# The long branch's second half product: per sequence and inside the If of its middle product

## Chip, cores and metric

One Trainium2 chip, one of its cores. The metric is the device time of one execution in microseconds (us): the median of three runs before, 114.1 us. Durations and the order of work come from one further, profiled execution.

## What is computed

32 sequences of 128 tokens by 128 features, float32. Each sequence goes through one of three small networks (layer 0) and then through one of eight experts (layer 1). Both layers end in a residual sum and a normalization.

```python
# layer 0; condition c[b] is 0, 1 or 2 for each sequence
out_nr  = gelu(x @ w1_nr  + b1_nr)  @ w2_nr  + b2_nr      # c == 0, short
out_tsr = gelu(x @ w1_tsr + b1_tsr) @ w2_tsr + b2_tsr     # c == 1, short
h   = gelu(x @ w1_sr + b1_sr)       # c == 2, the long branch: 256 wide
h   = gelu(h @ w2_sr + b2_sr)       # the middle product, 256 -> 128
out_sr = h @ w3_sr + b3_sr
y = layernorm(x + out) * gamma + beta
# layer 1; expert e[b] is 0..7
h = gelu(y @ Wi[e] + bi[e])         # 128 -> 512
o = h @ Wo[e] + bo[e]               # 512 -> 128
out = layernorm(o + y) * g[e] + be[e]
```

The inputs are fixed. In groups of four, the conditions of the 32 sequences are 0200, 0001, 2212, 0221, 1100, 1102, 1122, 0111: nine are long, five of them in groups 3 to 7.

## The kernel before

The work goes in eight groups n of four sequences (G = 4). Five engines each have a program written out by hand, and semaphores tie them. Groups 0 to 2 of layer 0 are done in a prologue. Then the main loop, g = 0 to 7, does layer 1 for group g (sequences i = 4g to 4g+3) and, woven in, layer 0 for group n = g+3 as long as n < 8. So the stages g = 0 to 4 hold both layers, and g = 5 to 7 layer 1 alone.

TensorE's pieces, each with its line:

- `first_product(n)`, L355: four products with each sequence's own first weights, into `p_lo`. For a long sequence that is the first half of the 256 features.
- `high_product(n)`, L363: one product of 128x512 over the whole group with the second half of the long branch's first weights, into `p_hi`, whether a sequence is long or not.
- `mid_product(n, c)`, L373 and L374: for each of the four sequences an `If_eq` on its condition register; where it is long, two products that overwrite its part of `p_lo`. It waits first for both halves' gelus (`lo_ready`, `hi_ready`).
- `last_product(n)`, L381: four products into `p_last`.
- `transpose_x(n)`, L345, and `transpose_n(n)`, L390: four transposes each into `p_t`, of the input and of the normalized output of layer 0.
- `hidden(i)`, L399: layer 1's first product of one sequence, four products of 128x128 into `p_hid[i % 2]`. It waits until the gelus of sequence i-2 have read that buffer (`hidT_ready`).
- `output(i)`, L412: layer 1's second product, four accumulating products; the first two wait for two gelus of the sequence, the last two for all four.

One product of 128x128 in float32 is two records each of PE and PEld, a transpose one. `load_values` (L162) reads four condition or expert numbers into registers; TensorE does it twice at the head of each stage, and once where n >= 8.

Before, TensorE's order in a stage g <= 4 is: hidden(i+1), first_product, output(i), high_product, [g = 0: transpose_n(1)], hidden(i+2), transpose_x(n+1) (g <= 3), output(i+1), mid_product, hidden(i+3), transpose_n(n-1), output(i+2), last_product, hidden(i+4), output(i+3).

ScalarE's (ACT) order is: the four gelus of sequence i+1 (`gelu_hidden`, L526), `gelu_lo` (L503) and `gelu_hi` (L507), each one instruction of 128x512, [g = 0: `copy_x1T(1)`], gelus of i+2, `copy_xT(n+1)` (L499), `gelu_fin(n)` (L515, four of 128x128), gelus of i+3, `copy_x1T(n-1)` (L520), gelus of i+4. `gelu_fin` waits for `mid_passed`, which the first product of hidden(i+3) raises.

VectorE (DVE), after last_product(n): `add_branch` (L592), statistics (L597), `add_expert` (L618) for the pair of which output(i+3) is the second, the means and variances (L602), the pair's own statistics (L623, L628), `finish_pair` (L632, L639), then `norm0` (L611), which writes `n_tok`. transpose_n(n) in the next stage waits for its last instruction. `finish_pair` has a `load_values` of its own. GpSimd (POOL) does the inverse deviations and the bias and residual sums. SyncE (SP) issues the loads and stores.

Where the order changes and what each instruction waits for can be read in the functions:

Of the kernel before, what the change touches and what calls it, by code (L numbers as in the profile page):

```python
# [16 lines left out]
def conditional_then_expert_layers(nc, x, indices, w0, rows0, cols0_dram, wi, wo, b_hid_dram, rows1, out):  # L17
# [17 lines left out]
    with ExitStack() as ctx:  # L35
# [301 lines left out]
        def _(pe):  # L337
# [22 lines left out]
            def high_product(n):  # L360
                if n >= 2:
                    pe.wait_ge(hi_ready, n if n > 2 else 1)
                nc.tensor.matmul(flat(at_hi[n][:]), w_in[:, 3, :], flat(xT[:, n % 2]), start=True, stop=True).then_inc(hi_done, 1)  # L363
# [29 lines left out]
            def hidden(i, after_mid=False):  # L393
# [11 lines left out]
            def output(i, e):  # L405
# [3 lines left out]
                for k in range(KI):  # L409
                    if k % 2 == 0:  # L410
                        pe.wait_ge(hidT_ready, KI * i + k + 2)
                    mm = nc.tensor.matmul(out_at, hidT[:, i % 2, k, :], flat(wo_sb[:, bass.ds(e, 1), k, :]),  # L412
                                          start=(k == 0), stop=(k == KI - 1))
                mm.then_inc(o_done, 1)
# [36 lines left out]
            for g in range(NG):  # L451
# [5 lines left out]
                hidden(i + 1)  # L457
                if n < NG:
                    first_product(n)
                if g == 0:  # L460
                    pe.wait_ge(wo_loaded, 16)
                output(i, ex[0])
                if n < NG:
                    high_product(n)
                if g == 0:
                    pe.wait_ge(x1T_copied, 1)
                    transpose_n(1)
                hidden(i + 2)
                if n + 1 < NG:
                    pe.wait_ge(x1T_copied, n - 1)  # L470
                    transpose_x(n + 1)
                output(i + 1, ex[1])
                if n < NG:
                    mid_product(n, c)
                hidden(i + 3, after_mid=n < NG)
                if n - 1 < NG:
# [5 lines left out]
                output(i + 2, ex[2])  # L482
                if n < NG:
                    last_product(n, br)
                if i + G < N:
                    hidden(i + G)
# [3 lines left out]
        def _(act):  # L490
# [58 lines left out]
            for g in range(NG):  # L549
                n = g + LEAD  # L550
                i = g * G
                gelu_hidden(i + 1, ex[1])
                if n < NG:
                    gelu_lo(n)
                    gelu_hi(n)
                if g == 0:
                    copy_x1T(1)
                gelu_hidden(i + 2, ex[2])
                if n + 1 < NG:
                    copy_xT(n + 1)  # L560
# [188 lines left out]
```

## Time and profile before

| what | us |
|---|---|
| median of three runs | 114.1 |
| lowest, highest | 114.02, 117.1 |
| the profiled execution: its time | 114.24 |
| the profiled execution: its span | 112.4 |
| TensorE busy in it | 97.4 |
| VectorE, ScalarE, GpSimd busy in it | 69.9, 66.5, 65.6 |

The span runs from the first to the last instruction of the core; what lies around it is 1.8 us. The profiled execution's own time is 0.1 us above the median, so differences worked out within it can be added to either. A matmul's listed duration contains its filling and draining; the chain of work shows the step from one group of products to the next.

### The profile page before, as it was taken

Reading aid. Unit: us, or ns where it says so; the run is one execution under the profiler, and the core shown is the slowest. Engines: PE = TensorE matmul, PEld = TensorE weight load, DVE = VectorE, ACT = ScalarE, POOL = GpSimd, SP = SyncE. Lnnn points to the kernel's source line nnn. Section 1 sums busy time; section 2 is a strip of 40 time slices with the busy share of each in tenths; the row PEclk is TensorE's granted clock in tenths of the full one; section 3 lists DMA queues with packets and bytes.
Section 4 is the critical chain, followed back from the end, with each engine's and each line's share of the span. In section 5 each row is a group of like instructions: output and inputs, shape, how many; then the busy total and the mean of one; then the engine's idle time right before and its main releaser. Section 6 shows DMA issues by size and latency. Waiting matters only on the chain.

```text
span 112.4 us, 3186 instructions
## 1 busy us (share of the span) xinstructions
PE 97.4 (87%) x768; PEld 90.6 (81%) x768; DVE 69.9 (62%) x269; ACT 66.5 (59%) x194; POOL 65.6 (58%) x134
## 2 busy tenths in 40 slices
PE   4999995289999999999999999998999899999200
PEld 4677694189799989998999899988998899999100
DVE  2060068993640985788477946885679758576672
ACT  2366963137659478866876578576775675756000
POOL 3008909599919199959693969197239818333220
PEclk9999999967999999999999999999999999999985
DMA  3999999998977216673346334533545430030311
GB/s 76 272 310 325 378 415 330 306 367 287 309 198 236 98 51 177 213 214 98 91 121 173 93 95 123 163 96 99 153 127 155 133 99 0 1 92 6 93 47 50
DMA packets 17589, 18.73 MB, mean 167 GB/s; under 512 B 1570, under 2 KB 12834, under 8 KB 17442
## 3 DMA queue, kind: packets, MB, share of 16 engines
q1 hardware_dynamic: 17280, 18.24, 52.8%
q10 hardware_dynamic: 290, 0.27, 1.0%
q8 instruction: 8, 0.13, 0.5%
q14 instruction: 11, 0.09, 0.3%
HBM read 16.40 MB, written 2.10 MB: 165 GB/s over the span
## 4 chain that ended last, share of the span: by engine, by line
PE 73%; DVE 8%; issue 5%; DMA 4%; ACT 3%; POOL 2%; DVEq 1%; SPq 1%; POOLq 0%; ACTq 0%
PE p_hid L399 23%; PE p_out L412 21%; PE p_hi L363 5%; PE p_lo L355 5%; PE p_last L381 5%; DMA tok<-in_x_dram 4%; PE p_t L390 3%; PE p_t L345 3%; DVE n_tok L611 2%; ACT x1T L520 1%; PE p_hid L355 1%; PE p_lo L374 1%; PE p_lo L373 1%; DVE tok L639 1%; PE p_hid L345 1%
## 5 line engine op out<-in xcount | busy, mean ns | idle before, releaser
L526 ACT ACTIVATE hidT<-p_hid,b_hid 128x128 f32<-128x128 f32 x128 | 36.8, 373 | 18.6 <-PE p_hid L399 18.5
L399 PE MATMUL p_hid<-x1T,w_hid 128*128 128x128 f32 x256 | 35.1, 283 | 1.3 <-ACT x1T L520 1.0
L399 PEld LDWEIGHTS p_hid<-x1T,w_hid 128*128 128x128 f32 x256 | 32.5, 198 | 3.7 <-issue 2.4
L412 PE MATMUL p_out<-wo_sb,hidT 128*128 x248 | 32.8, 275 | 0.0
L412 PEld LDWEIGHTS p_out<-wo_sb,hidT 128*128 128x128 f32 x248 | 30.2, 192 | 0.0
L261 POOL TENSOR_TENSOR tok<-tok,b_last 128x128 f32<-128x128 f32 x32 | 13.8, 467 | 7.0 <-DMA b_last<-in_rows_dram 7.0
L611 DVE TENSOR_SCALAR n_tok<-tok,mv,rstd 128x128 f32<-128x128 f32 x32 | 15.1, 531 | 2.0 <-POOL rstd L268 1.8
L632 DVE SCALAR_TENSOR_TENSOR tok<-tok,mv,g_row 128x128 f32<-128x128 f32 x32 | 10.0, 351 | 8.6 <-DVE mv L628 7.6
L280 POOL TENSOR_TENSOR tok<-tok,bo_row 128x128 f32<-128x128 f32 x32 | 14.0, 468 | 0.2 <-POOL tok L272 0.2
L618 DVE TENSOR_TENSOR tok<-p_out,tok 128x256 f32<-128x256 f32 x15 | 6.4, 424 | 10.2 <-PE p_out L412 6.5
L592 DVE TENSOR_TENSOR tok<-p_last,tok 128x512 f32<-128x512 f32 x7 | 4.8, 686 | 11.5 <-PE p_last L381 11.5
L289 POOL TENSOR_TENSOR rstd<-var,minus_half 128x2 f32<-128x2 f32 x15 | 10.5, 703 | 2.2
L287 POOL TENSOR_TENSOR var<-mv,eps 128x2 f32<-128x2 f32 x15 | 3.3, 220 | 13.3 <-DVE mv L628 13.3
L639 DVE SCALAR_TENSOR_TENSOR tok<-tok,rstd,be_row 128x128 f32<-128x128 f32 x32 | 10.5, 367 | 0.4 <-DVE tok L632 0.4
L266 POOL TENSOR_TENSOR var<-mv,eps 128x4 f32<-128x4 f32 x8 | 1.6, 203 | 15.6 <-DVE mv L602 15.6
L272 POOL TENSOR_TENSOR tok<-n_tok,gb_row 128x512 f32<-128x512 f32 x8 | 10.2, 1270 | 0.2 <-DVE n_tok L611 0.2
L520 ACT ACTIVATE x1T<-p_t,cols 128x512 f32<-128x512 f32 x8 | 6.5, 810 | 4.1 <-PE p_t L390 4.1
L515 ACT ACTIVATE h_fin<-p_lo,b_fin 128x128 f32<-128x128 f32 x24 | 6.9, 369 | 3.1 <-PE p_hid L399 2.9
L268 POOL TENSOR_TENSOR rstd<-var,minus_half 128x4 f32<-128x4 f32 x8 | 8.2, 1019 | 0.6
L390 PE MATMUL p_t<-ident,n_tok 128*128 128x128 f32 x32 | 4.9, 274 | 3.5 <-DVE n_tok L611 3.5
L381 PEld LDWEIGHTS p_last<-w_last,h_fin 128*128 128x128 f32 x56 | 6.8, 192 | 1.2 <-issue 1.2
L381 PE MATMUL p_last<-w_last,h_fin 128*128 x56 | 7.6, 278 | 0.2
(72 smaller groups left out, 115.3 us busy)
## 6 DMA issues: line engine op xcount, KB each, us to landing
w_hid<-in_wi_dram SPq DMA_DIRECT2D x32, 256.0 KB, 3.4
wo_sb<-in_wo_dram SPq DMA_DIRECT2D x1, 2048.0 KB, 12.2
tok<-in_x_dram SPq DMA_DIRECT2D x7, 256.0 KB, 5.5
out_dram<-tok SPq DMA_DIRECT2D x7, 256.0 KB, 2.4
w_first<-in_w_dram SPq DMA_DIRECT2D x20, 64.0 KB, 3.6
bo_row<-in_rows_dram SPq DMA_DIRECT2D x1, 512.0 KB, 5.9
g_row<-in_rows_dram SPq DMA_DIRECT2D x1, 512.0 KB, 5.4
be_row<-in_rows_dram SPq DMA_DIRECT2D x1, 512.0 KB, 7.3
```

What stands on the lines that cost most here:

```text
L261: nc.gpsimd.tensor_tensor(out=at, in0=at, in1=b_last[:, bass.ds(br[j], 1), :], op=ALU.add).then_inc(xb_ready, 1)
L272: nc.gpsimd.tensor_tensor(out=group(tok, n), in0=n_tok[:, n % 2], in1=gb0_row[:, 0:1, :].broadcast_to([P, G, H]), op=ALU.mult).then_inc(re ...
L280: nc.gpsimd.tensor_tensor(out=at, in0=at, in1=bo_row[:, bass.ds(ex[j], 1), :], op=ALU.add).then_inc(biased, 1)
L289: nc.gpsimd.tensor_tensor(out=rstd1[:, par, :], in0=var1[:, par, :], in1=minus_half[:, 0:2], op=ALU.pow).then_inc(rstd1_ready, 2)
L381: mm = nc.tensor.matmul(at_last[n][:, j, :], h_fin[:, n % 2, j, :], flat(w_last[:, bass.ds(br[j], 1), :]), start=True, stop=True)
L390: mm = nc.tensor.transpose(p_t[:, j, :], n_tok[:, n % 2, j, :], ident[:])
L399: mm = nc.tensor.matmul(p_hid[i % 2][:, k, :], w_hid[:, i % SLOTS, k * P:(k + 1) * P], x1T[:, i, :], start=True, stop=True)
L412: mm = nc.tensor.matmul(out_at, hidT[:, i % 2, k, :], flat(wo_sb[:, bass.ds(e, 1), k, :]), start=(k == 0), stop=(k == KI - 1))
L526: nc.scalar.activation(hidT[:, i % 2, k, :], p_hid[i % 2][:, k, :], ACT.Gelu, bias=b_hid[:, bass.ds(e, 1), k]).then_inc(hidT_ready, 1)
L611: nc.vector.tensor_scalar(n_tok[:, par, j, :], tok[:, n * G + j, :], mv0[:, par, j, 0:1], rstd0[:, par, j:j + 1], ALU.subtract, ALU.mult). ...
L632: nc.vector.scalar_tensor_tensor(out=at, in0=at, scalar=mv1[:, i // 2 % 2, i % 2, 0:1], in1=g1_row[:, bass.ds(e, 1), :], op0=ALU.subtract, ...
L639: nc.vector.scalar_tensor_tensor(out=at, in0=at, scalar=rstd1[:, i // 2 % 2, i % 2:i % 2 + 1], in1=be1_row[:, bass.ds(e, 1), :], op0=ALU.m ...
```

## The change

The product of the long branch's second half is done per sequence and only for long sequences, in groups 3 to 7. It goes into the If of the middle product, and a whole `hidden` or `output` is done between the two. So each such piece of layer 1 stands in the program twice, once in the If and once in its Else. ScalarE does not know the condition: for each sequence it does one gelu of 128x128 on `p_hi`, after `hi_done`, which the second-half product raises in the If and the first product of the `hidden` or `output` in the Else.

```diff
             def high_product(n):
-                if n >= 2:
-                    pe.wait_ge(hi_ready, n if n > 2 else 1)
+                if n == 2:
+                    pe.wait_ge(hi_ready, 1)
...
+            def high_and_middle_around(n, j, c, between):
+                at = at_lo[n][:, j, :]
+                pe.wait_ge(hi_ready, 3 + G * (n - 3) + j)
+                with pe.If_eq(c[j], SR):
+                    nc.tensor.matmul(p_hi[:, j, :], w_in[:, 3, :], xT[:, n % 2, j, :], start=True, stop=True).then_inc(hi_done, 1)
+                    between(False)
+                    pe.wait_ge(lo_ready, n + 1)
+                    pe.wait_ge(hi_ready, 3 + G * (n - 3) + j + 1)
+                    nc.tensor.matmul(at, w_mid[:, 0, :], h_lo[:, n % 2, j, :], start=True, stop=False)
+                    nc.tensor.matmul(at, w_mid[:, 1, :], h_hi[:, n % 2, j, :], start=False, stop=True)
+                with pe.Else():
+                    between(True)
...
-                    if k == 0 and after_mid:
-                        mm.then_inc(mid_passed, 1)
+                    if k == 0 and for_hi:
+                        mm.then_inc(hi_done, 1)
...
# TensorE, one stage with n < 8 (the order before is in the section above)
+                if g == 0:
+                    pe.wait_ge(wo_loaded, 16)
                 if n < NG:
                     first_product(n)
+                    hidden(i + 1)
+                    high_and_middle_around(n, 0, c, lambda alone: output(i, ex[0], for_hi=alone))
+                    if g == 0:
+                        pe.wait_ge(x1T_copied, 1)
+                        transpose_n(1)
+                    high_and_middle_around(n, 1, c, lambda alone: hidden(i + 2, for_hi=alone))
+                    if n + 1 < NG:
+                        pe.wait_ge(x1T_copied, n - 1)
+                        transpose_x(n + 1)
+                    high_and_middle_around(n, 2, c, lambda alone: output(i + 1, ex[1], for_hi=alone))
                     if n + 1 < NG:
                         pe.wait_ge(xT_copied, n + 2)
                     else:
                         pe.wait_ge(x1T_copied, n - 1)
                     transpose_n(n - 1)
+                    high_and_middle_around(n, 3, c, lambda alone: hidden(i + 3, for_hi=alone))
+                    output(i + 2, ex[2], after_mid=True)
+                    hidden(i + G)
                     last_product(n, br)
...
                 output(i + 3, ex[3])
# ScalarE
+            def gelu_hi_of(n, j):
+                act.wait_ge(hi_done, 3 + G * (n - 3) + j + 1)
+                nc.scalar.activation(h_hi[:, n % 2, j, :], p_hi[:, j, :], ACT.Gelu, bias=cols0[:, SR_HI:SR_HI + 1]).then_inc(hi_ready, 1)
...
                 if n < NG:
                     gelu_lo(n)
-                    gelu_hi(n)
...
+                    gelu_hi_of(n, 0)
+                    gelu_hidden(i + 1, ex[1])
+                    if g == 0:
+                        copy_x1T(1)
+                    gelu_hi_of(n, 1)
+                    if n + 1 < NG:
+                        copy_xT(n + 1)
+                    gelu_hi_of(n, 2)
+                    gelu_hidden(i + 2, ex[2])
+                    gelu_hi_of(n, 3)
+                    copy_x1T(n - 1)
                     gelu_fin(n)
+                    gelu_hidden(i + 3, ex[3])
```

The stages with n >= 8 keep their order on both engines. VectorE's, GpSimd's and SyncE's programs are not touched.

## Rows read from the trace of the kernel before

**Rows 1.** The page: busy time by engine, and the chain by engine.

```profile
PE 97.4 (87%) x768; PEld 90.6 (81%) x768; DVE 69.9 (62%) x269; ACT 66.5 (59%) x194; POOL 65.6 (58%) x134
...
PE 73%; DVE 8%; issue 5%; DMA 4%; ACT 3%; POOL 2%; DVEq 1%; SPq 1%; POOLq 0%; ACTq 0%
```

**Rows 2.** The chain in order of time: start us, us, what.

```profile
49.81 0.89 PE p_lo L355 x8
...
51.59 0.86 PE p_hi L363 x2
...
53.35 0.44 PE p_t L345 x4
...
54.68 0.22 PE p_lo L373 x2
54.90 0.22 PE p_lo L374 x2
```

**Rows 3.** Busy time by stretch, cut where each last_product gives way.

```profile
22.00:26.00 4.00, 3.04 (x17) 3.06 (x17) 3.55 (x13) 1.92 (x5) 3.82 (x7) 0.69 1.01 346
...
36.10:46.96 10.86, 10.86 (x92) 10.27 (x91) 7.94 (x31) 8.03 (x25) 8.06 (x17) 1.00 0.42 128
46.96:58.07 11.11, 11.11 (x96) 10.63 (x95) 8.06 (x31) 8.02 (x25) 8.59 (x17) 1.00 0.48 143
58.07:69.63 11.56, 11.56 (x100) 11.08 (x99) 8.07 (x31) 8.03 (x25) 8.28 (x17) 1.00 0.40 117
69.63:80.45 10.82, 10.47 (x88) 9.83 (x87) 7.86 (x31) 7.54 (x24) 6.49 (x13) 1.00 0.43 123
80.45:87.47 7.02, 6.42 (x58) 6.26 (x57) 5.88 (x23) 4.15 (x15) 3.86 (x9) 1.00 0.55 157
```

**Rows 4.** Timeline, stage g = 4, around the middle product's four Ifs.

```profile
75.16 0.69 ACT L507 ACTIVATE h_hi<-p_hi,cols 128x512 f32<-128x512 f32 x1 [0.83 <-PE p_hi L363]
...
75.85 1.06 PE L412 MATMUL p_out<-wo_sb,hidT 128*128 x8
...
77.26 1.13 PE L399 MATMUL p_hid<-x1T,w_hid 128*128 128x128 f32 x8 [0.35 <-ACT hidT L526]
```

**Rows 5.** Timeline, g = 2: a product's first quarter, and the gelu it releases.

```profile
54.96 1.06 PE L399 MATMUL p_hid<-x1T,w_hid 128*128 128x128 f32 x8
...
55.48 1.15 ACT L515 ACTIVATE h_fin<-p_lo,b_fin 128x128 f32<-128x128 f32 x4 [0.37 <-PE p_hid L399]
```

**Rows 6.** Timeline, ScalarE, stage g = 1.

```profile
42.63 1.15 ACT L526 ACTIVATE hidT<-p_hid,b_hid 128x128 f32<-128x128 f32 x4 [0.30 <-PE p_hid L399]
...
43.65 0.60 ACT L499 COPY xT<-p_t 128x512 f32<-128x512 f32 x1
...
44.37 1.14 ACT L515 ACTIVATE h_fin<-p_lo,b_fin 128x128 f32<-128x128 f32 x4
```

**Rows 7.** Timeline, VectorE, prologue: a load of four registers before it.

```profile
6.55 0.63 DVE L587 COPY w_first<-w_in 128x128 f32 x4 [0.43 <-issue]
```

**Rows 8.** Timeline, VectorE between last_product(4) and transpose_n(4).

```profile
48.95 0.42 DVE L618 TENSOR_TENSOR tok<-p_out,tok 128x256 f32<-128x256 f32 x1 [0.19 <-PE p_out L412]
...
51.95 1.56 DVE L611 TENSOR_SCALAR n_tok<-tok,mv,rstd 128x128 f32<-128x128 f32 x4
```

**Rows 9.** Timeline: norm0(7), and the transposes that wait for it.

```profile
85.64 1.68 DVE L611 TENSOR_SCALAR n_tok<-tok,mv,rstd 128x128 f32<-128x128 f32 x4
...
87.47 0.63 PE L390 MATMUL p_t<-ident,n_tok 128*128 128x128 f32 x4 [0.60 <-DVE n_tok L611]
```

**Rows 10.** Timeline, stage g = 0: copy_x1T(1), and transpose_x(4) behind it.

```profile
29.89 0.77 ACT L520 ACTIVATE x1T<-p_t,cols 128x512 f32<-128x512 f32 x1
...
30.72 0.66 PE L345 MATMUL p_t<-ident,tok 128*128 128x128 f32 x4
```

**Rows 11.** Timeline: the issue of wo_sb. The page: its time to landing.

```profile
8.52 0.42 SPq L218 DMA_DIRECT2D wo_sb<-in_wo_dram  x1
...
wo_sb<-in_wo_dram SPq DMA_DIRECT2D x1, 2048.0 KB, 12.2
```

More of the change, by code:

```diff
@@ L391, in transpose_n, with hidden @@
                 mm.then_inc(x1T_done, 1)
-            def hidden(i, after_mid=False):
+            def hidden(i, for_hi=False):
                 pe.wait_ge(w_hid_loaded[i % SLOTS], 16 * (i // SLOTS) + 16)
@@ L400, in hidden, with output @@
                                           start=True, stop=True)
-                    if k == 0 and after_mid:
-                        mm.then_inc(mid_passed, 1)
+                    if k == 0 and for_hi:
+                        mm.then_inc(hi_done, 1)
                 mm.then_inc(hid_done, 1)
-            def output(i, e):
+            def output(i, e, for_hi=False, after_mid=False):
                 out_at = p_last[:, 0, :] if i == N - 1 else p_out[i // 2 % 2][:, i % 2, :]
@@ L413, in output @@
                                           start=(k == 0), stop=(k == KI - 1))
+                    if k == 0 and for_hi:
+                        mm.then_inc(hi_done, 1)
+                    if k == 0 and after_mid:
+                        mm.then_inc(mid_passed, 1)
                 mm.then_inc(o_done, 1)
@@ L456, in _ @@
                     c, br = load_branches(n)
-                hidden(i + 1)
+                if g == 0:
+                    pe.wait_ge(wo_loaded, 16)
                 if n < NG:
                     first_product(n)
[L460 to L476, printed above, removed]
+                    hidden(i + 1)
[8 more added lines that the diff above has]
+                    high_and_middle_around(n, 2, c, lambda alone: output(i + 1, ex[1], for_hi=alone))
                     if n + 1 < NG:
@@ L481, in _ @@
                     transpose_n(n - 1)
-                output(i + 2, ex[2])
-                if n < NG:
+                    high_and_middle_around(n, 3, c, lambda alone: hidden(i + 3, for_hi=alone))
+                    output(i + 2, ex[2], after_mid=True)
+                    hidden(i + G)
                     last_product(n, br)
-                if i + G < N:
-                    hidden(i + G)
+                else:
+                    hidden(i + 1)
+                    output(i, ex[0])
+                    hidden(i + 2)
+                    output(i + 1, ex[1])
+                    hidden(i + 3)
+                    if n == NG:
+                        pe.wait_ge(x1T_copied, n - 1)
+                        transpose_n(n - 1)
+                    output(i + 2, ex[2])
+                    if i + G < N:
+                        hidden(i + G)
                 output(i + 3, ex[3])
@@ L551, in _ @@
                 i = g * G
-                gelu_hidden(i + 1, ex[1])
                 if n < NG:
                     gelu_lo(n)
-                    gelu_hi(n)
[L556 to L560, printed above, removed]
-                if n < NG:
-                    gelu_fin(n)
-                gelu_hidden(i + 3, ex[3])
-                if n - 1 < NG:
-                    copy_x1T(n - 1)
+                    gelu_hi_of(n, 0)
[9 more added lines that the diff above has]
+                    copy_x1T(n - 1)
+                    gelu_fin(n)
+                    gelu_hidden(i + 3, ex[3])
+                else:
+                    gelu_hidden(i + 1, ex[1])
+                    gelu_hidden(i + 2, ex[2])
+                    gelu_hidden(i + 3, ex[3])
+                    if n == NG:
+                        copy_x1T(n - 1)
                 if i + G < N:
```

## The prediction, made before the change was run

> **What bounds the kernel now.** I read the page first. TensorE is busy for 97.4 us of 112.4 and holds 73% of the chain that ended last [rows 1]; no other engine comes near. The chain in order of time gives its prices: 0.89 us for each run of four products (first, last, hidden, output), 0.86 for high_product, 0.44 for four transposes, 0.44 for the two middle products of one long sequence [rows 2]. Then I cut the main loop where each last_product ends. The four stages g = 1 to 4 last 10.86, 11.11, 11.56 and 10.82 us [rows 3]. In the first three TensorE is busy throughout. Such a stage is ten runs of four (8.9), two sets of transposes (0.88), high_product (0.86), and 0.44 for each long sequence, of which there are 0, 1 and 2, as the matmul counts x92, x96 and x100 show. Without high_product and long sequences that is 9.8. So less TensorE work should shorten a stage, if nothing late takes its place. Two places are already late. In g = 4 TensorE stands 0.52 us after output [rows 4], and transpose_n(7) starts 7.02 us after last_product(7) ends, behind norm0(7) [rows 3, 9].
>
> **What goes, and what TensorE gets for it.** Five high_products of 0.86 go, 4.3 us. Five single products of 0.22 come, half of a middle pair [rows 2], 1.1 us. That is 3.2 us less work. The rest of the estimate is about gates.
>
> **The gate at each If.** In each of the four blocks of a stage TensorE now waits for the previous block's gelu of the second half, which ScalarE starts on that block's first product. From the start of a run to a gelu released by its first product it is 0.52 us [rows 5]; a single gelu ends about 0.37 after its start (from 1.15 for four at a step of 0.257, that is 43.65 less 42.63 over four [rows 6]). 0.52 + 0.37 = 0.89: the gelu ends just as the block does. Behind it TensorE's sequencer must see the semaphore and take the If. In g = 4 the last gelu it waited for ended at 75.85, four Ifs were passed over, and the next product started at 77.26 [rows 4]: 1.41 us. Seeing a semaphore and starting costs 0.15 (norm0 ends at 87.32, transposes start at 87.47 [rows 9]), so one If costs (1.41 - 0.15) / 4 = 0.315, and one gate 0.315 + 0.15 = 0.47 us. Before, the four Ifs stood together behind work issued ahead; now each stands behind a gelu. An If costs from nothing (all 1.41 were something else) to 0.47; I take 0.315, from the only place that shows it bare.
>
> The Trainium skill has a lower price ("Advanced Engine Details and Errata", Control Flow Timing: a compare-and-branch of about 108 ns). The 1.41 us of this trace disagrees; by that figure the gate would be 0.26 us, and the sum would be about 1.2 us lower. It is the third rival below, worked out there from rows alone.
>
> **The gate at the head of a stage.** ScalarE's order puts copy_x1T and gelu_fin ahead of the gelus of sequence i+3, and last_product now stands behind hidden(i+4). By the walk below those gelus end some 0.2 us after last_product, so the sequencer, which holds at the third product of output(i+3), gets free 0.29 us after it (0.1 in the stages behind long sequences). Before it had over a microsecond of lead. Then come two loads of registers. VectorE's load of four stood it 0.43 [rows 7]; TensorE's are not shown bare. Bounds: nothing, if they hide, and 1.3 us for both. I take 2 x 0.43 = 0.86, the nearest row. first_product starts 1.15 us after last_product ends in place of 0.89: 0.26 lost, 0.07 in the later stages.
>
> **The walk of stage g = 1, no long sequence** (zero is the end of last_product(3)). first 1.15 to 2.04, hidden to 2.93, output(i) to 3.82, and its gelu ends at 3.82. Gate: hidden(i+2) 4.29 to 5.18. The gelus of i+1 are done at 4.7, the gelu of block 1 at 5.18; transpose_x runs to 5.62; gate: output(i+1) 5.65 to 6.54. ScalarE copies xT from 5.92 to 6.5, so transpose_n starts at 6.65, and the gelu of block 2, behind that copy, ends at 7.01. Gate: hidden(i+3) 7.48 to 8.37. Then output, hidden, last: 11.04. Before it was 10.86 [rows 3]: 0.18 us more, although 0.86 of work is gone.
>
> VectorE is just short of deciding here: from the end of last_product(4), 46.96, norm0(4) ended at 53.51, 6.55 us [rows 3, 8]. add_expert had waited 0.19 us for output(i+3), which now ends earlier than it is wanted. 6.36 + 0.15 = 6.5 us is the earliest transpose_n, against 9.5 us of TensorE work in between before and 5.8 now. So even with free gates a stage without long sequences lasts 6.5 + 0.44 + 4 x 0.89 = 10.5.
>
> **The other stages.** g = 2, long sequence in block 3: its product and middle pair put in 0.66: 7.48 + 0.22 + 0.89 + 0.44 + 2.67 = 11.70, against 11.11: +0.59. g = 3, long in blocks 2 and 3, head at 0.96: the gelu of block 2 is behind the xT copy, so its middle pair starts 0.4 late, at 6.97; transpose_n to 7.85; then 4.22: 12.07 against 11.56: +0.51. g = 4, no transpose_x: transpose_n at 6.5, end 10.5 against 10.82: -0.32. g = 0, long in blocks 1 and 2: high_product goes (-0.86) and two single products come (+0.44). Counted from the start of output(0), ScalarE does block 0's gelu 0.52 to 0.78, those of sequence 1 to 1.80, copy_x1T(1) to 2.6 and block 1's to 2.97, so that the middle pair can start at 3.12; TensorE gets there after 0.89 + 0.44 + 0.22 + 0.89 = 2.44, 0.68 early. The next pair is late by 0.43, behind the xT copy as in g = 3. And the 0.3 us that transpose_x(4) stood behind copy_x1T(1) [rows 10] is not lost a second time: -0.42 + 0.68 + 0.43 - 0.3 = +0.4.
>
> **The last stretch.** last_product(7) has moved behind hidden(20), so only six runs lie between it and transpose_n(7), 5.3 us, where VectorE needs 7.02 less 0.19. hidden(20) no longer fills that gap: 6.83 in place of 7.02 - 0.89 = 6.13, +0.70. After transpose_n(7) nothing is changed.
>
> **The remaining edits, at nothing.** ScalarE does four gelus of 128x128 for one of 128x512, about 0.35 us more a stage; it is busy 8.0 of 11 us [rows 3], and the walk holds its order. The wait for the expert's weights moves ahead of first_product(3); issued at 8.5, with 12.2 us to landing, they are there at 21 [rows 11], and hidden(1) begins after 24. Duplicated code adds no issued instruction but what the Ifs cost. VectorE, GpSimd and the DMAs have their own order.
>
> **Sum.** 0.4 + 0.18 + 0.59 + 0.51 - 0.32 + 0.70 = +2.06 us: 114.24 + 2.06 = 116.3 us in the profiled execution's terms; its time is 0.1 above the median, which makes no difference here. About 2%, which is also what a measurement of this kernel can tell from no change.
>
> **Rivals.**
> 1. *All gates hide; VectorE decides (not slower).* The sequencer passes each If while the array still works. For it: before, the Ifs of g = 2 and 3 left no gap. Against: there work issued ahead covered them, and g = 4 shows the gap. Stages: 10.5 - 10.86, 11.16 - 11.11, 11.16 - 11.56, 10.5 - 10.82 = -1.03; g = 0 -0.4; end +0.7: 113.5 us. It decides when the gate is under 0.1 us. If VectorE's chain, too, were out of the way (fill alone), 3.2 us saved less 0.7: 111.7 us.
> 2. *The jump over a long arm is dearer than one over two products (slower).* Each If now jumps over a whole run, 16 PE and PEld instructions and more, and long arms end in a jump over the Else. The rows show only short jumps. If it costs double, 0.315 more at about ten bare gates plus the jumps of long arms: +3 us, 119.3. It passes the bound of 2% from 0.02 us more a gate. In the same direction: TensorE's idle time lets its clock fall, as the 0.69 at 22 to 26 us, after a long stall [rows 3]. Against that: g = 4 stood 0.5 us at full clock.
>    The Trainium skill ("Runtime: NRT & Kernel Launch", Instruction fetch mechanics) says that a taken branch out of the fetched window stalls for a fetch. No row here shows one.
> 3. *An If is nearly free, the gate is 0.15.* The 1.41 us were a wait that I misread. Then j = 1 and j = 3 save 0.3 each in g = 1 and 2, once in g = 3, little in g = 4: -1.8, 114.5 us.
>
> **How the numbers follow.** The forecast has 0.50, with 115.2 to 117.6 of its own; 0.22 of it lies over 116.4, the bound of slower. Rival 1 has 0.10 at 113.5 and 0.05 at 111.7; rival 2 0.18; rival 3 0.17. Faster by over 2% (under 111.8): 0.05. Slower by over 2%: 0.22 + 0.18 = 0.40. Within: 0.55. The range leaves out the 0.05 and half of rival 2: 113.0 to 118.4.
>
> **What would show it.** Right: in g = 1 to 4 about 1 us of TensorE idle time a stage, in gaps of 0.3 to 0.5 before the second and fourth block; these gaps released by ScalarE's h_hi of 128x128, or put down to issue; last_product to last_product 11.0, 11.7, 12.1, 10.5; transpose_n(7) 6.8 us after last_product(7). Wrong: gaps under 0.2 at the Ifs (rival 1 or 3), transpose_n waiting for n_tok in every stage (rival 1), gaps over 0.7 (rival 2), or a first_product that follows output(i+3) without a gap (the register loads hide).

## The result, and the profile after

| | before | changed |
|---|---|---|
| median of four runs, us | 114.06 | 118.67 |
| lowest, highest | 113.39, 117.1 | 118.04, 120.43 |
| ratio, 95% interval | | 1.041 [1.033, 1.048] |
| profiled execution: time, span | 114.24, 112.4 | 118.70, 116.6 |

A ratio leaves disturbed runs of either kernel out, so it need not be that of two medians, and three of the profiled executions below (last_product first, the old order with Ifs, the new order alone) were such runs and are used for their stages at full clock alone. The changed kernel is slower by 4.6 us. The forecast had 116.3, with 118.4 as the upper end, so the direction was half foreseen and the size was not. The page of the changed kernel (busy time; the chain by engine; two groups of instructions):

```profile
PE 98.3 (84%) x768; PEld 91.9 (79%) x768; DVE 69.7 (60%) x269; ACT 68.4 (59%) x209; POOL 65.6 (56%) x134
...
PE 68%; DVE 9%; issue 8%; ACT 4%; DMA 3%; POOL 2%; DVEq 1%; SPq 1%; POOLq 0%; ACTq 0%
...
L535 ACT ACTIVATE h_hi<-p_hi,cols 128x128 f32<-128x128 f32 x20 | 7.5, 376 | 4.2 <-PE p_out L427 3.3
...
L355 PE MATMUL p_lo<-xT,w_first 128*128 128x128 f32 x48 | 7.9, 316 | 2.3 <-issue 2.3
```

Against [rows 1], TensorE's share of the chain fell from 73 to 68% and "issue" rose from 5 to 8%: time in which the engine waited for nothing that a record shows. The last line says where: 2.3 us of idle time ahead of first_product. TensorE's busy time did not fall by the 3.2 us of work that went. Most of that is in how it is listed: a run of four is listed with 1.06 us and the next one starts 0.89 after it, so a gap behind a run uncovers 0.17, and the run after a gap takes 0.08 more (below). In the four stages g = 1 to 4 alone the busy time fell by 0.37 us [rows 3, and the lines below], where 2.8 of work went. Some 1.2 us is the clock at the start: with the start held (below) the busy time is 98.0 before and 97.7 changed. So from here on I count stages, as in [rows 3]:

```profile
38.21:49.33 11.12, 10.48 (x90) 9.98 (x89) 8.19 (x31) 8.31 (x29) 8.27 (x17) 1.00 0.39 121
49.33:61.60 12.27, 11.27 (x96) 10.78 (x95) 7.96 (x31) 8.38 (x29) 8.94 (x18) 1.00 0.43 123
61.60:74.17 12.57, 11.77 (x102) 11.37 (x101) 7.97 (x31) 8.59 (x29) 7.83 (x15) 1.00 0.38 109
74.17:85.05 10.88, 10.11 (x87) 9.60 (x85) 7.77 (x31) 7.89 (x28) 6.01 (x11) 1.00 0.37 104
85.05:91.78 6.73, 5.76 (x51) 5.44 (x49) 5.79 (x23) 3.98 (x16) 3.86 (x9) 1.00 0.56 160
```

In each stage about 0.6 to 1 us of TensorE is idle, where before it had none in three of the four. Now the whole budget, in us, against the forecast's own terms (the last line counts hidden(4) and hidden(20) as the forecast did):

| part | forecast | measured |
|---|---|---|
| up to the start of hidden(0): 22.97 to 23.95 | 0 | +0.98 |
| g = 0, hidden(0) to the end of last_product(3): 13.14 to 14.26, less the 0.89 of hidden(4) | +0.40 | +0.23 |
| g = 1 to 4: 44.35 to 46.84 | +0.96 | +2.49 |
| last stretch: 7.02 less 0.89, to 6.73 | +0.70 | +0.60 |
| after transpose_n(7): 24.9 to 24.8 | 0 | -0.1 |

So the excess over the forecast lies in two places: the stages g = 1 to 4, by 1.5 us, and the start, by 1.0. Half of the latter, 0.46, is transpose_n(0) at half clock. The timeline of stage g = 1 shows the first (TensorE, and the gelus it waits for):

```profile
37.07 2.20 ACT L554 ACTIVATE hidT<-p_hid,b_hid 128x128 f32<-128x128 f32 x8
...
38.21 1.06 PE L427 MATMUL p_out<-wo_sb,hidT 128*128 x8
39.76 1.13 PE L355 MATMUL p_lo<-xT,w_first 128*128 128x128 f32 x8 [0.49 <-issue]
...
41.62 1.06 PE L427 MATMUL p_out<-wo_sb,hidT 128*128 x8
42.04 0.37 ACT L535 ACTIVATE h_hi<-p_hi,cols 128x128 f32<-128x128 f32 x1 [0.43 <-PE p_out L427]
42.82 1.13 PE L414 MATMUL p_hid<-x1T,w_hid 128*128 128x128 f32 x8
...
45.69 1.13 PE L414 MATMUL p_hid<-x1T,w_hid 128*128 128x128 f32 x8
```

Read steps, not durations: a run of four that follows closely starts 0.89 after the one before. output(3) starts at 38.21, so first_product could start at 39.10; it starts at 39.76, 0.66 late. output(4) starts at 41.62 and hidden(6) at 42.82 and not 42.51: 0.31 late, the gate at block 2. Such a run after a gap is listed with 1.13 and steps by 0.97: each gap costs another 0.08. The register loads between the two, on TensorE's own sequencer (name, count: least/median/most in ns, when):

```profile
L162 PEldq TENSOR_LOAD <-expert_of x1: 338/338/338, 38.5 to 38.5; - x1
L162 PEldq TENSOR_LOAD <-branch x1: 328/328/328, 39.1 to 39.1; - x1
...
L162 PEldq TENSOR_LOAD <-expert_of x1: 689/689/689, 49.6 to 49.6; - x1
L162 PEldq TENSOR_LOAD <-branch x1: 327/327/327, 50.5 to 50.5; - x1
```

The first two are stage g = 1, the last two g = 2. The gelus of sequence 3 end at 38.2 (eight are grouped above, at steps of about 0.26, and those of sequence 3 are the first four). Then the loads begin, 0.6 us lies between their starts, and as much again until the product: 1.55 us from gelus to first_product. In g = 2 one load took 0.69, and the gap is 1.02. The gaps of all four stages:

| TensorE late, us | g = 1 | g = 2 | g = 3 | g = 4 |
|---|---|---|---|---|
| ahead of first_product: forecast | 0.26 | 0.26 | 0.07 | 0.07 |
| measured | 0.66 | 1.02 | 0.70 | 0.63 |
| ahead of block 2: forecast | 0.47 | 0.47 | 0.47 | 0.47 |
| measured | 0.31 | 0.31 | 0.44 | 0.32 |

### The profile page after: what moved, and what is told of

Same layout as the page of the kernel before. It is cut to its first block, busy times and chain, and to the rows that moved or that the text cites. A ratio compares the mean times of both kernels' runs of the same rounds, so it can differ in the third digit from the quotient of the medians.

```text
span 116.6 us, 3205 instructions
## 1 busy us (share of the span) xinstructions
PE 98.3 (84%) x768; PEld 91.9 (79%) x768; DVE 69.7 (60%) x269; ACT 68.4 (59%) x209; POOL 65.6 (56%) x134
## 4 chain that ended last, share of the span: by engine, by line
PE 68%; DVE 9%; issue 8%; ACT 4%; DMA 3%; POOL 2%; DVEq 1%; SPq 1%; POOLq 0%; ACTq 0%
PE p_hid L414 23%; PE p_out L427 18%; PE p_lo L355 6%; PE p_last L396 5%; DMA tok<-in_x_dram 3%; PE p_t L405 3%; PE p_t L345 2%; ACT hidT L554 2%; DVE n_tok L646 2%; PE p_hi L363 1%; PE p_lo L386 1%; DVE stats L632 1%; ACT x1T L548 1%; DVE tok L627 1%; PE p_hid L355 1%
## 5 line engine op out<-in xcount | busy, mean ns | idle before, releaser
L554 ACT ACTIVATE hidT<-p_hid,b_hid 128x128 f32<-128x128 f32 x128 | 36.1, 386 | 10.7 <-PE p_hid L414 10.7
L289 POOL TENSOR_TENSOR rstd<-var,minus_half 128x2 f32<-128x2 f32 x15 | 10.5, 702 | 2.2
L674 DVE SCALAR_TENSOR_TENSOR tok<-tok,rstd,be_row 128x128 f32<-128x128 f32 x32 | 10.5, 368 | 0.4 <-DVE tok L667 0.4
L535 ACT ACTIVATE h_hi<-p_hi,cols 128x128 f32<-128x128 f32 x20 | 7.5, 376 | 4.2 <-PE p_out L427 3.3
L355 PE MATMUL p_lo<-xT,w_first 128*128 128x128 f32 x48 | 7.9, 316 | 2.3 <-issue 2.3
L355 PEld LDWEIGHTS p_lo<-xT,w_first 128*128 128x128 f32 x48 | 7.2, 228 | 3.0 <-issue 3.0
L527 ACT ACTIVATE h_lo<-p_lo,cols 128x512 f32<-128x512 f32 x6 | 4.1, 688 | 8.2 <-PE p_lo L355 8.2
(79 smaller groups left out, 118.4 us busy)
```

The source lines that it names most:

```text
L289: nc.gpsimd.tensor_tensor(out=rstd1[:, par, :], in0=var1[:, par, :], in1=minus_half[:, 0:2], op=ALU.pow).then_inc(rstd1_ready, 2)
L355: mm = nc.tensor.matmul(at_lo[n][:, j, :], w_first[:, n % 3, j, :], xT[:, n % 2, j, :], start=True, stop=True)
L554: nc.scalar.activation(hidT[:, i % 2, k, :], p_hid[i % 2][:, k, :], ACT.Gelu, bias=b_hid[:, bass.ds(e, 1), k]).then_inc(hidT_ready, 1)
L674: nc.vector.scalar_tensor_tensor(out=at, in0=at, scalar=rstd1[:, i // 2 % 2, i % 2:i % 2 + 1], in1=be1_row[:, bass.ds(e, 1), :], op0=ALU.m ...
```

## Experiments

All ratios are to the kernel before on the same chip. "Stages" is the sum of g = 1 to 4 in the profiled execution, cut at last_product as above: 44.35 before, 46.84 changed. It is the steadier measure, since medians also carry the start, of which more below.

**The register loads.** Both loads for the next stage are issued between output(i+2) and hidden(i+4), behind work issued ahead.

```diff
-                _, ex = load_values(pe, "pe_ex", expert_of, i, G, E - 1)
-                if n < NG:
-                    c, br = load_branches(n)
...
                     output(i + 2, ex[2], after_mid=True)
+                    _, ex_next = load_values(pe, ..., expert_of, i + G, G, E - 1)
+                    if n + 1 < NG:
+                        c, br_next = load_branches(n + 1)
                     hidden(i + G)
```

> The changed kernel, with TensorE's two register loads for the next stage moved from the head of the stage to between output(i+2) and hidden(i+4). Theory A (three kinds of gate add up: the register loads behind the gelus of sequence i+3 at the head of a stage, the waits in front of the blocks, the moved last_product): the 0.63 to 1.02 us that TensorE stands before each first_product of stages 1 to 4 goes, until transpose_n waits for norm0 at 6.5 us after last_product; 2.3 us in all, 118.7 to 116.4. Rival B (the sequencer has no lead anywhere, so the loads only stand somewhere else): the gap moves in front of hidden(i+4), 118.2 or more. Rival C (most of the loss is in the prologue, where the clock stood lower for longer, and in the doubled code): 118 or more, and no gap goes.

Measured: 115.69 us, ratio 1.015 [1.008, 1.022]; stages 10.70, 11.88, 12.51, 10.44 = 45.53. Its timeline:

```profile
36.81 1.06 PE L427 MATMUL p_out<-wo_sb,hidT 128*128 x8
37.70 1.06 PE L355 MATMUL p_lo<-xT,w_first 128*128 128x128 f32 x8
```

The step is 0.89 and there is no gap, and so in all four stages: the idle time at the head was the loads. 1.3 us come back of the 3.0 that the four gaps held, where 2.3 was expected. The rest stays away because the loads are bare at the new place too, when the last gate let TensorE run dry (gaps of 0.17, 0.69 and 0.63 ahead of hidden(i+4) in g = 1 to 3), and transpose_n now waits for n_tok by 0.2 to 0.3.

**The gate inside the If.** The wait for the previous block's gelu stands in the long arm alone. The four sequences' products share `p_hi`, and the wait keeps TensorE from writing one part of it while ScalarE reads another; no run here shows what would happen without it. In the short arm nothing is written there.

```diff
-                pe.wait_ge(hi_ready, 3 + G * (n - 3) + j)
                 with pe.If_eq(c[j], SR):
+                    pe.wait_ge(hi_ready, 3 + G * (n - 3) + j)
```

> The changed kernel, with the wait for the previous block's gelu moved into the If, so that a block whose sequence is not long has no gate (15 of 20 blocks). Theory A: the 0.31 to 0.44 us before the second block, and the 0.13 to 0.31 before the third or fourth, go together with the 0.08 of restart at each; transpose_n meets norm0 in stage 4: 1.9 us in all, 116.8. Rival B (the compare-and-branch itself, not the wait, makes the gap): the gaps stay at 0.2 or more, 118.2 or more. Rival C as before: 118 or more.

Measured: 116.32, ratio 1.023 [1.016, 1.030]; stages 10.49, 11.92, 12.07, 10.45 = 44.93, 1.9 under the changed kernel. Blocks 1 and 2 of stage g = 1, then transpose_n and block 4:

```profile
39.71 1.06 PE L427 MATMUL p_out<-wo_sb,hidT 128*128 x8
40.61 1.06 PE L414 MATMUL p_hid<-x1T,w_hid 128*128 128x128 f32 x8
...
42.83 0.60 PE L405 MATMUL p_t<-ident,n_tok 128*128 128x128 f32 x4
43.27 1.06 PE L414 MATMUL p_hid<-x1T,w_hid 128*128 128x128 f32 x8
```

The steps are 0.89 and 0.44: with the wait gone, an If that is passed over costs nothing, as its work is issued ahead. The gaps at the head stay (0.60, 1.06, 0.69 and 0.64).

**last_product ahead of hidden(i+4)**, as before the change.

```diff
                     output(i + 2, ex[2], after_mid=True)
-                    hidden(i + G)
                     last_product(n, br)
+                    hidden(i + G)
```

> The changed kernel with last_product back in front of hidden(i+4). Theory A: transpose_n(7) waits 0.7 to 0.9 us less behind norm0(7), but last_product now meets the last gelu of gelu_fin about 0.2 us too early in every stage: 118.0 to 118.9. Rival B (the order alone is worth what I said, and gelu_fin is early enough): 117.9 or less, with transpose_n(7) starting at once behind hidden(23) or within 0.1. Rival C: no change beyond 0.3.

Measured: 117.52 where 118.0 to 118.9 was expected, ratio 1.029 [1.021, 1.037]; stages 11.08, 12.12, 12.56, 10.87 = 46.63. From the end of the pair last_product(7), hidden(20) to transpose_n(7) it is 6.13 in place of 6.73. So the last stretch gives all of the 0.6 back, but the stages give only 0.2: here last_product waits for gelu_fin, by 0.24 to 0.35 in every stage. hidden(i+4) had covered that.

**The Ifs in the old order.** The kernel before, whole but for high_product, which becomes one product of 128x128 in an If per sequence; gelu_hi stays one instruction of 128x512.

```diff
+            def high_product_of_long(n, c):
+                pe.wait_ge(hi_ready, n)
+                for j in range(G):
+                    with pe.If_eq(c[j], SR):
+                        nc.tensor.matmul(p_hi[:, j, :], w_in[:, 3, :], xT[:, n % 2, j, :], start=True, stop=True)
...
-                    high_product(n)
+                    high_product_of_long(n, c)
```

> The kernel before, with high_product of groups 3 to 7 replaced by four Ifs that each do one product of 128x128 where the sequence is long; one gelu of 128x512 as before, released by the first product of hidden(i+2); nothing else moved. Theory A (TensorE's work was worth its 3.2 us, and the new order took it away): the Ifs lie behind work issued ahead, stages 1 to 4 last 0.4 to 0.6 us less each, 111.8 against 114.1. Rival B (less TensorE work is not worth anything here, the gelus and VectorE pace the stages): 113.8 to 114.3. Rival D (four Ifs together stand bare twice a stage, at 1.0 us each): 115 to 117.

Measured: 113.98 (111.6 to 115.09) where 111.8 was expected, ratio 0.986 [0.975, 0.997]. Stages 10.20, 10.71, 11.15, 10.08 = 42.14: 2.2 under the kernel before, where 2.8 of work went (4 x 0.86 less 3 x 0.22). The saving is real once no gate stands in its way. The median shows little of it, as its four runs spread over 3.5 us; with the start held (below) it shows.

**Loads early and the gate in the If, together**: both diffs above.

> The edits of the loads-early run and of the gate-in-the-If run together in the changed kernel. Theory A (gates add, until transpose_n meets norm0): stages 1 to 4 last 10.4, 11.4, 11.9 and 10.4 us, because transpose_n then starts 6.5 to 6.6 us after last_product in stages 1, 2 and 4, and the loads stay bare by about 0.6 behind a long sequence in the fourth block; the sum is 1.2 us under the gate-in-the-If run's 44.9. Rival B (one of the two edits only uncovers the other's gap): 44.6 or more, no better than the better of the two alone. Either way above the 42.1 of the four Ifs in the old order.

Measured: 116.4 (114.42 to 118.34, too wide for a ratio); stages 10.56, 11.89, 11.94, 10.44 = 44.83, only 0.1 under the gate alone and not the 1.2 of Theory A; its Rival B was right. TensorE now waits for VectorE:

```profile
41.04 1.06 PE L427 MATMUL p_out<-wo_sb,hidT 128*128 x8
42.56 0.63 PE L405 MATMUL p_t<-ident,n_tok 128*128 128x128 f32 x4 [0.46 <-DVE n_tok L652]
```

transpose_n(3) starts 0.63 late in g = 1; in g = 2 and 4 it is 0.61 and 1.04. In g = 1 that is 6.42 us after the stage's start at 36.14: the floor of VectorE's chain that the forecast had at 6.5. In the new order four runs of 0.89 stand behind it, so no edit of the gates brings a stage without long sequences under some 10.4; the old order has fewer behind it and reaches 10.08.

**The start held.** Before transpose_n(0) TensorE stands about 3 us for VectorE, and its granted clock is then 0.50 for a while. Windows of the changed kernel, then of a second measurement of it (time, PE, PEld, DVE, ACT, POOL, granted clock, DMA share, GB/s):

```profile
22.00:24.00 2.00, 1.04 (x5) 0.67 (x5) 1.97 (x7) 0.78 (x1) 1.80 (x3) 0.50 1.01 380
24.00:26.00 2.00, 2.00 (x9) 2.00 (x10) 2.00 (x8) 0.00 (x0) 1.82 (x4) 0.50 1.12 350
26.00:28.00 2.00, 2.00 (x11) 2.00 (x11) 0.15 (x3) 1.40 (x5) 1.92 (x5) 0.51 1.02 372
```

```profile
22.00:24.00 2.00, 1.35 (x6) 1.38 (x7) 2.00 (x6) 0.51 (x1) 1.83 (x2) 0.54 1.02 359
24.00:26.00 2.00, 2.00 (x13) 2.00 (x12) 1.27 (x7) 1.15 (x4) 1.91 (x6) 0.60 1.03 348
26.00:28.00 2.00, 2.00 (x20) 2.00 (x19) 0.89 (x1) 1.46 (x4) 2.00 (x2) 1.00 1.03 334
```

The same code, and about 3 us more at the half rate (1.2 in place of 2.4 GHz), with 11 records of PE in place of 20 between 26 and 28. The second measurement:

> The changed kernel as it is, once more. Theory W (the 1 us and more by which its start was longer, in the matmuls of the prologue and in the spell at clock 0.50, is chance of the run and does not come from the change): stages 1 to 4 last 46.8 us again, within 0.3, while hidden(0) starts anywhere from 22.6 to 25 us; the median comes out lower than 118.7, near 117, or the kernel before comes out higher than 114. Rival (the longer start belongs to this program): hidden(0) at 23.9 or later, median 118.4 or more against 114.

Measured: 117.88 (116.52 to 119.96), ratio 1.020 [1.011, 1.028]; stages 46.79, as the first time to 0.05. So the stages' part holds and the median's other part moves. One source of it lies earlier. The trace's record of the granted clock does not reach back to the start of the span; it begins, with 1.00, at 6.4 us in the kernel before, 7.5 in the changed one, 5.1 in its second measurement and 10.0 in the old order with Ifs, and the 1.00 shown for anything earlier is no reading. first_product of group 0 in the old order with Ifs, then first_product(3) of the changed kernel at a granted clock of 0.50:

```profile
6.77 1.92 PE L355 MATMUL p_lo<-xT,w_first 128*128 128x128 f32 x8
```

```profile
25.79 1.92 PE L355 MATMUL p_lo<-xT,w_first 128*128 128x128 f32 x8
```

The same 1.92 us, where 1.06 is usual: the clock had not risen yet. In these four profiles transpose_n(0) starts at 21.38, 21.90, 21.06 and 23.07 us, the later the later the record begins. To take the spell after the standstill out, 24 transposes of the identity into a buffer not yet in use stand ahead of transpose_n(0), in three kernels: the changed one, the one before, and the old order with Ifs.

```diff
             pe.wait_ge(xT_copied, 4)
+            for _ in range(24):
+                nc.tensor.transpose(p_out[0][:, 0, :], ident[:], ident[:])
             transpose_n(0)
```

> The changed kernel with 24 dummy transposes in front of transpose_n(0), where TensorE stands about 3 us for norm0(0). Theory W (the spell at a granted clock of 0.50 that follows this standstill costs time at the start, and its length differs from run to run): the clock stays at 1.00, transpose_n(0), hidden(0), first_product(3) and hidden(1) take 0.44, 0.89, 0.89 and 0.89 us in place of 1.1, 1.8, 1.7 and 1.1; 2 to 2.5 us less, 116.2 to 116.7. Rival (clock falls anyway, or the next wait takes it back): 118 or more.

> The kernel before, with the same 24 dummy transposes. Theory W: hidden(0) and hidden(1) 0.89 us in place of 1.64 each and first_product(3) 0.89 in place of 1.27, 1.9 us less, 112.2. So the change's price, measured with both kernels kept warm, comes out at 3.3 us (stages 1 to 4 with the last stretch) plus what stage 0 itself lost, near 4.0. Rival: 113.5 or more.

> The four Ifs in the old order, with the same 24 dummy transposes. Theory W and A add: 112.2 less 2.2 for stages 1 to 4 less 0.4 for stage 0: 109.6, and the scatter of the runs falls under 1 us. Rival: the start is not what scattered; 111 or more with a scatter as before.

| with the 24 transposes | median | ratio to before | stages |
|---|---|---|---|
| changed | 115.51 | 1.007 [1.003, 1.012] | 46.73 |
| before | 113.03 | 0.983 [0.973, 0.993] | 44.50 |
| old order, Ifs | 110.39 | 0.963 [0.956, 0.969] | 41.82 |

The changed one came out 0.7 us under its expectation, the other two 0.8 over theirs. The window of 22 to 24 us in the changed one with them:

```profile
22.00:24.00 2.00, 1.18 (x9) 1.05 (x9) 2.00 (x6) 0.58 (x2) 1.87 (x2) 1.00 1.07 358
```

The granted clock stays at 1.00 and nine of its ten runs lie between 115.12 and 115.83. With the start held the change costs 115.51 - 113.03 = 2.5 us, of which 2.2 in the stages; the expectation had it near 4.0. The stage g = 0 can now be read without the half clock, from hidden(0) to the end of last_product(3), in the kernel before and then in the changed one:

```profile
23.06 1.13 PE L399 MATMUL p_hid<-x1T,w_hid 128*128 128x128 f32 x8 [0.96 <-ACT x1T L522]
...
35.00 1.06 PE L399 MATMUL p_hid<-x1T,w_hid 128*128 128x128 f32 x8
```

```profile
22.63 1.13 PE L414 MATMUL p_hid<-x1T,w_hid 128*128 128x128 f32 x8 [0.96 <-ACT x1T L550]
...
35.41 1.06 PE L427 MATMUL p_out<-wo_sb,hidT 128*128 x8
```

That is 11.94 and 12.78 less 0.89, a change of -0.05; the last stretch changes by +0.59. hidden(0) itself starts 0.43 earlier in the changed kernel, in code that is the same, so from hidden(0) on the change costs 2.7 us. The old order with Ifs beats both kernels, 2.6 under the one before with the same start, as its stages are (44.50 less 41.82 = 2.7, where 2.8 of work went). Its stages:

```profile
34.73:44.81 10.08, 10.04 (x90) 9.88 (x89) 8.13 (x29) 8.00 (x25) 7.32 (x15) 1.00 0.40 121
44.81:55.33 10.52, 10.52 (x96) 10.52 (x95) 8.53 (x34) 7.99 (x25) 9.33 (x19) 1.00 0.56 167
55.33:66.48 11.15, 11.15 (x102) 11.15 (x101) 8.07 (x31) 8.01 (x25) 8.22 (x17) 1.00 0.42 122
66.48:76.55 10.07, 9.60 (x86) 9.44 (x85) 7.78 (x31) 7.52 (x24) 6.46 (x13) 1.00 0.45 131
```

TensorE is busy throughout in the second and third. Four Ifs stand together there, and four more at the middle product, with no gap at either.

**The new order alone.** The kernel before with the whole high_product of 128x512, the four middle Ifs together, and the order of the changed kernel on TensorE and ScalarE; start held.

```diff
+                    first_product(n)
+                    hidden(i + 1)
+                    high_product(n)
+                    output(i, ex[0])
...
+                    output(i + 1, ex[1])
+                    mid_product(n, c)
...
+                    transpose_n(n - 1)
+                    hidden(i + 3)
+                    output(i + 2, ex[2], after_mid=True)
+                    hidden(i + G)
+                    last_product(n, br)
```

> The kernel before with the 24 dummy transposes and the changed order on TensorE and ScalarE, but with the whole 128x512 product, its one gelu, and the four Ifs of the middle product together as they were. Theory A (the order puts the register loads behind the gelus of sequence i+3, and that alone costs 0.6 to 1.0 us a stage): first_product stands 0.6 to 1.0 us late in stages 1 to 4, which last 11.4, 11.9, 12.3 and 11.0; 115 to 116 us against the 112.9 of the kernel before kept warm. So the 3.2 us of saved work pays for the gates at the blocks and no more. Rival B (the order is free, the Ifs with the waits between them are the whole loss): 113.5 or less, stages within 0.15 of the kernel before.

Measured: 117.53 where 115 to 116 was expected, ratio 1.024 [1.018, 1.030]; stages 11.74, 12.02, 12.24, 11.89 = 47.89, of which the first and last are the ones above the expectation. Its timeline at the head of g = 1, transpose_n in g = 1 and g = 4, and these two stages:

```profile
37.98 1.06 PE L412 MATMUL p_out<-wo_sb,hidT 128*128 x8
39.48 1.13 PE L355 MATMUL p_lo<-xT,w_first 128*128 128x128 f32 x8 [0.44 <-issue]
```

```profile
45.69 0.63 PE L390 MATMUL p_t<-ident,n_tok 128*128 128x128 f32 x4 [0.22 <-issue]
...
81.84 0.63 PE L390 MATMUL p_t<-ident,n_tok 128*128 128x128 f32 x4 [0.79 <-issue]
```

```profile
37.98:49.72 11.74, 11.09 (x92) 10.29 (x91) 7.78 (x31) 8.05 (x26) 8.89 (x18) 1.00 0.40 118
...
73.98:85.87 11.89, 10.66 (x88) 9.86 (x87) 7.76 (x31) 7.56 (x25) 6.01 (x11) 1.00 0.41 114
```

The gap of 0.61 is there in every stage without any of the new gates and without the doubled code. The order by itself costs 47.89 - 44.50 = 3.4 us in the stages. Not all of that is the loads: this kernel's four middle Ifs stand directly ahead of transpose_n, recorded from 44.5 to 45.3 and from 80.5 to 81.5 in g = 1 and 4, and with no work issued ahead transpose_n is late, by 0.38 us in g = 1 and 0.96 in g = 4 (they push a middle pair back by 0.14 in g = 2). The changed kernel has no such place, so the two differ by more than the product. As totals, the changed kernel is 1.2 better (46.73), where in the old order the product per sequence gives 2.7; how much of the 1.5 between them is the gates at the Ifs is not separated. The direct figure is the run with the gate inside the If: 44.93 against 44.35, so with its gates mostly gone the new order still loses 0.6.

**The gelus of i+3 ahead of gelu_fin on ScalarE**, in the changed kernel, start held: if it is those gelus that hold the loads back, earlier ones should close the gap.

```diff
                     copy_x1T(n - 1)
-                    gelu_fin(n)
                     gelu_hidden(i + 3, ex[3])
+                    gelu_fin(n)
```

> The changed kernel kept warm at the start, with ScalarE's gelus of sequence i+3 put ahead of gelu_fin. Theory A (what the new order costs at the head of a stage comes from ScalarE's queue: those gelus end 1.5 us before first_product, and output(i+3) and the two register loads hang on them): the gap before first_product falls from 0.6 to 1.0 us to under 0.2; gelu_fin ends 1 us later and last_product stands 0.1 to 0.4 us for it; net 1 to 2 us less than the changed kernel kept warm, 113.5 to 114.5. Rival (last_product, delayed, delays VectorE and so everything behind by the same): 115.3 or more.

Measured: 116.36, ratio 1.015 [1.009, 1.022]; stages 46.88. A miss: the gap ahead of first_product is 0.55, 0.77, 0.54, 0.45 and not closed. The timeline and the loads of its stage g = 2:

```profile
46.39 1.15 PE L396 MATMUL p_last<-w_last,h_fin 128*128 x8 [0.15 <-ACT h_fin L545]
...
49.04 1.13 PE L355 MATMUL p_lo<-xT,w_first 128*128 128x128 f32 x8 [0.60 <-issue]
```

```profile
L162 PEldq TENSOR_LOAD <-expert_of x1: 532/532/532, 47.6 to 47.6; - x1
L162 PEldq TENSOR_LOAD <-branch x1: 328/328/328, 48.4 to 48.4; - x1
```

Now last_product waits for gelu_fin, which ends at 46.92, and the loads still start only 0.2 us after output(i+3) does. ScalarE has eight gelus to do there for two consumers that TensorE takes one after the other; I take it that whichever four come last hold the sequencer, so that the gate is the two engines' common order at the stage's end. That reading fits this run and is not shown by one of its own.

**The same, with the gate in the If as well**, start held.

> The same, and the wait for the previous block's gelu inside the If. Theory A: the block gaps go too, until transpose_n meets norm0 6.5 us after last_product ends; stages 1 to 4 about 10.5, 11.5, 11.9 and 10.5, 112.5 to 113.3, about the kernel before kept warm (112.9) and over the 110.4 of the four Ifs in the old order. Rival (the new order can be had for nothing once its gates are gone): 111.5 or less.

Measured: 115.35, ratio 1.004 [0.999, 1.008]; stages 11.07, 11.68, 11.82, 10.88 = 45.45. A miss again: 112.5 to 113.3 was expected, and the stages are above the 44.93 of the gate in the If alone. The gains don't add, for last_product's wait for gelu_fin comes with the swap.

## Why the prediction was wrong

Two terms of the sum failed: the head of a stage was priced too low, and the start was put at nothing. The other gates came out too dear, which hid part of the first.

1. *The head of a stage: the step that failed.* It said that two loads cost 2 x 0.43 = 0.86 and that first_product is 0.26 late, 0.07 behind long sequences. The place was right, the size not. Taken from the nearest row, an engine's one bare load [rows 7], the term left out what lies between two loads and between the last and a product. From the gelus' end it measured 1.55 us in g = 1 against 0.09 + 0.86, above even the bound of 1.3 that the forecast gave the loads. And the sequencer's lead, which was to grow behind long sequences, did not: 0.70 and 0.63 in g = 3 and 4 against 0.07. The four gaps hold 3.01 us in place of 0.66. Moving the loads removed every one of them. That g = 1 still lasted 11.12 us for the 11.04 of the walk is luck: 0.40 more at the head and 0.24 from point 3, less 0.42 at blocks 2 and 4 and some smaller waits.
2. *The gate at each If: right in place, a little dear.* 0.41 us in g = 1, from the end of the gelu at 42.41 to the product at 42.82, against 0.47; the gap 0.31 for 0.47 at block 2, and 0.12 for 0.39 at block 4 of g = 1. The compare-and-branch itself is recorded, in the changed kernel where it is taken, then where it falls through, and below that the four of g = 4 in the kernel before:

```profile
L381 PEldq COMPARE_BRANCH  x1: 207/207/207, 42.4 to 42.4; - x1
...
L381 PEldq COMPARE_BRANCH  x1: 68/68/68, 56.8 to 56.8; - x1
```

```profile
L372 PEldq COMPARE_BRANCH  x4: 200/206/318, 76.0 to 76.8; - x4
```

   So an If passed over takes 0.21 by its record, once 0.32 in the row of four, which start 0.27 apart, and not 0.315 each: of the 1.41 us from which I had worked it out, part was not Ifs. Rival 3, the cheap If, had the direction. The Trainium skill ("Advanced Engine Details and Errata", Control Flow Timing) puts a compare-and-branch at about 108 ns; this trace has 68 and 207.
3. *Each gap costs 0.08 more than its length.* Not in the forecast; two to four gaps a stage, about 1 us in the four stages by my count of the steps. Points 1 and 3, less what point 2 gave back and less the later waits of a stage, which shrank as TensorE came to them later (the middle pair of g = 3 waits 0.09 and not 0.40), make the 1.5 us of the stages.
4. *The last stretch: right*, +0.60 for +0.70, and VectorE's floor of 6.5 for transpose_n, too: 6.42 where it decides. *g = 0: near by luck.* The +0.23 for +0.40 holds a longer spell at half clock; with the start held it is -0.05, as the two middle pairs wait 0.45 and 0.09 us and not 0.68 and 0.43.
5. *Rival 1 false*: the gates don't hide. VectorE decides only once other gates are gone: in g = 4 with the gate inside the If, and in g = 1, 2 and 4 with the loads early, where transpose_n starts 6.4 us after the stage does. It had its price right, 10.5 for a stage with free gates and no long sequence: 10.56 and 10.44 with loads and gate both moved. *Rival 2 false in its mechanism*: the jump over a long arm is recorded with the same 0.21 as before over two products, a gap of 0.31 is explained by a 0.41 gate without it, and with the wait moved inside the If the same long jumps leave no gap. The Trainium skill ("Runtime: NRT & Kernel Launch", Instruction fetch mechanics) says that a taken branch out of the fetched window stalls for a fetch; here the recorded branch and the wait fill the gaps, and no run shows such a stall. The time came out near the one that this rival gave, 119.3, for another reason.
6. *The start: put at nothing, and it moved the time out of the range.* The forecast named the clock only as a side remark. hidden(0) starts anywhere from 22.3 to 24.9 us in the profiles of kernels with the same code up to there, mostly the later the later the clock record begins, and the half rate after the standstill lasts about 3 us in five of them and about 7 in three. Of the 4.2 us by which the changed kernel's span is longer, 0.98 is ahead of hidden(0) and some 0.3 is half clock within g = 0 (+0.23 against -0.05). With the start held, the change costs 2.5 us, near the +2.06 of the sum, though by other terms: stages +2.2 for +0.96, g = 0 -0.05 for +0.40, last stretch +0.59 for +0.70, and 0.4 less ahead of hidden(0), which is not the change's. Why the clock rises early in one run and late in the next, and why the changed kernel's median carries 4.6 us in one session and 2.7 in the next (117.88 - 115.14), stays open.

The error behind point 1 is one of method: a duration was taken for a cost. What the sequencer does bare has to be measured from release to product, and the trace of before had no such place: it records both loads of g = 1 with 0.33 us each, at 36.0 and 36.5, but first_product comes at 38.79.

## What to carry to other kernels

Before moving work to cut an engine's load, look at what its sequencer does at the new joints: register loads and waits that were free behind work issued ahead cost over a microsecond once the engine runs dry in front of them. Try the saving alone in the old order first; here it was worth 2.6 us, and the order that was to carry it cost 3.4 by itself. And where a median spreads by more than the effect, hold the part that spreads (here the clock after a standstill) before judging the rest.

## What the runs showed of the hardware

- A load of four registers on TensorE's sequencer took 0.33 us, at times 0.53 or 0.69; from the start of the first of two in a row to the next product it was 1.2 to 1.6 us (the changed kernel, g = 1 to 4). An If passed over took 0.21 us, at times 0.32 to 0.34 (before, g = 4: the last of four); one that falls through 0.07.
- After each gap the first run of four products steps by 0.97 in place of 0.89 us.
- After about 3 us of standstill the granted clock was 0.50, the lower of its two levels, for about 7 us in one profile of the changed kernel and about 3 in the other; 24 transposes in the pause kept it at 1.00 and brought the kernel before to a ratio of 0.983 to itself, the changed one from 118.67 and 117.88 to 115.51.
- Near 6.7 us first_product took 1.92 us in the old order with Ifs, 1.44 in the changed kernel and 1.06 in the kernel before. The trace's clock record begins at 10.0, 7.5 and 6.4 us in them; the 1.00 that the windows show ahead of that is no reading, and 1.92 is also what such a run takes at a granted clock of 0.50.
